# Expert tiles ordered by their index within the expert, with the self attention's first three items placed beside the last tiles

**Trace summary.** How to read it: one execution, slowest core, us unless ns; L and a number is a source line. 1 busy time by engine, 2 the same in 40 slices (tenths; PEclk the granted TensorE clock), 3 DMA queues, 4 the chain that set the end, 5 groups by cost and what they waited for, 6 DMA issues and landing times.

```text
span 1422.1 us, 37956 instructions
## 1 busy us (share of the span) xinstructions
PE 1334.1 (94%) x11646; PEld 1011.9 (71%) x11647; DVE 872.0 (61%) x2370; ACT 727.3 (51%) x2349; POOL 385.5 (27%) x907
## 2 busy tenths in 40 slices
PE   6999999995999859999999989999999999999998
PEld 4777667674889747777757667777777776676666
DVE  6899989986323257778620148888888885123200
ACT  4666666662433327677741236666666665112211
POOL 0112221222000067777420113343343432001000
PEclk9999999996999969999999999999999999999999
DMA  4111111133522110000400000000000000000000
GB/s 109 49 48 53 33 53 47 53 104 102 184 95 70 56 33 21 16 16 19 163 1 6 3 9 13 7 11 5 11 8 8 11 0 1 0 1 1 13 13 26
DMA packets 42427, 52.45 MB, mean 37 GB/s; under 512 B 4680, under 2 KB 35128, under 8 KB 42232
## 3 DMA queue, kind: packets, MB, share of 16 engines
q1 hardware_dynamic: 39288, 44.25, 10.0%
q0 software_dynamic: 3072, 7.34, 1.7%
HBM read 37.69 MB, written 13.89 MB: 36 GB/s over the span
## 4 chain that ended last, share of the span: by engine, by line
PE 60%; issue 18%; DVE 9%; POOL 8%; DMA 2%; ACT 2%; DVEq 1%; SPq 0%; POOLq 0%; ACTq 0%
PE psum L389 9%; PE psum L1526 8%; PE psum L1505 7%; PE psum L358 6%; PE psum L436 5%; PE psum L948 4%; PE psum L970 4%; PE psum L417 4%; PE psum L448 4%; PE psum L430 3%; DVE nmax L365 2%; PE psum L1284 2%; DVE work L404 2%; PE psum L301 2%; POOL work L1066 2%
## 5 line engine op out<-in xcount | busy, mean ns | idle before, releaser
L374 ACT ACTIVATE wa<-psum,nmax 112x375 f32<-112x375 f32 x512 | 286.1, 573 | 124.4 <-DVE nmax L365 122.8
L365 DVE TENSOR_REDUCE nmax<-psum 112x2 f32<-112x750 f32 x256 | 229.8, 934 | 43.2 <-PE psum L358 40.3
L389 PE MATMUL psum<-const,wa 112*125 112x112 f32 x1536 | 238.6, 282 | 4.2 <-DVE work L404 2.7
L389 PEld LDWEIGHTS psum<-const,wa 112*125 112x125 f32 x1536 | 202.9, 189 | 40.1 <-issue 17.4
L404 DVE COPY work<-psum 125x448 f32<-125x448 f32 x256 | 156.8, 614 | 7.2 <-PE psum L389 7.2
L358 PE MATMUL psum<-work 32*112 32x375 f32 x1024 | 119.2, 519 | 5.4 <-issue 3.5
L417 PEld LDWEIGHTS psum<-work 125*32 125x32 f32 x3072 | 71.0, 110 | 69.9 <-issue 43.0
L1526 PE MATMUL psum<-arena 128*112 128x256 f32 x512 | 113.6, 380 | 0.8 <-ACT arena L1515 0.6
L1526 PEld LDWEIGHTS psum<-arena 128*112 128x112 f32 x512 | 89.9, 177 | 22.8 <-issue 2.3
L1517 ACT ACTIVATE arena<-psum,cols 128x448 f32<-128x448 f32 x64 | 39.9, 633 | 128.7 <-PE psum L1526 86.6
L374 ACT ACTIVATION_READ_ACCUMULATOR wa<-psum,nmax (+1 forms) x512 | 105.0, 205 | 0.0
(11 more groups left out here) (230 smaller groups left out, 2426.5 us busy)
## 6 DMA issues: line engine op xcount, KB each, us to landing
work<-slots_x SPq DMA_DIRECT2D x35, 128.0 KB, 2.0
slots_y<-work SPq DMA_DIRECT2D x35, 128.0 KB, 1.7
arena<-in_w1e SPq DMA_DIRECT2D x16, 256.0 KB, 2.7
arena<-in_w2e SPq DMA_DIRECT2D x16, 256.0 KB, 3.2
work<-in_ctxT SPq DMA_DIRECT2D x16, 187.5 KB, 2.4
work<-in_ctx SPq DMA_DIRECT2D x16, 187.5 KB
slots_x<-arena SPq DMA_DIRECT2D x8, 352.0 KB
wa<-in_a_li SPq DMA_DIRECT2D x2, 1024.0 KB, 8.5
```

The costliest lines, as they stand in the source:

```text
L365: ve.tensor_reduce(nmax[:, 2 * p:2 * p + 2], psS[0:S, r:r + 2, 0:L], AX.X, ALU.max, negate=True).then_inc(self.mx.sem, 1)
L374: ae.activation(self.Pr[:, 2 * (p % 4) + i, :], psS[0:S, r, 0:L], ACT.Exp, bias=nmax[:, 2 * p + i:2 * p + i + 1], accum_out=sums[:, bass.d ...
L389: ins = te.transpose(bank[0:LK, i * S:(i + 1) * S], self.Pr[:, 4 * (g % 2) + r, kb * LK:(kb + 1) * LK], ident[0:S, 0:S])
```

**Old kernel.**

| what | before |
|---|---|
| median of 3 runs | 1428.17 us |
| profiled execution, its own time | 1423.91 us |
| profiled execution, span | 1422.1 us |
| PE busy | 1334.1 us (94%) |
| VectorE (DVE) busy | 872.0 us (61%) |
| ScalarE (ACT) busy | 727.3 us (51%) |
| GpSimd (POOL) busy | 385.5 us (27%) |
| DMA moved | 52.45 MB |

**Reference program.**

```python
x = x + cross_attention0(ln(x), ctx)            # 16 heads of 16
# mixture of experts on ln(x): 1792 tokens, 8 experts, the best two of each token
logits = x @ router_w.T;  top2, idx = top_k(logits, 2);  p = softmax(top2)
y_e = gelu(x @ w1[e].T + b1[e]) @ w2[e].T + b2[e]      # 256 -> 512 -> 256
x = x + sum over the two experts of p * y_e
# self attention (16 heads of 32), each with layer norms, gelu feed forward;
# then cross attention to ctx
x = x + block(ln(x), ctx)
x = x + gated_feed_forward(ln(x))               # relu, 256 -> 1024 -> 256
```

**Modification.** The tile list goes by layers: first tile 0 of every expert that needs one, then tile 1 of every expert, and so on; unneeded tiles are left out, and idle ones fill the list to 35. The list is found by a running count over 14 layers x 8 experts, a match against the tile's number on 40 partitions, and two small transposes on PE. `slots_y` gets the layout of `slots_x` (16,256 rows), so a token's row in it needs no translation. Rows that no tile writes are cleared by 16 stores of 1016 rows (1.04 MB) each, one per item of the first attention.

With this order, the rows of items 0..b lie in the first tiles of the list, and the gather of item b waits for those alone: 8, 16, 24 and 32 tiles for items 0 to 3. The gathers, sums and norms of items 0 to 2 are written into the vector and GpSimd streams beside the last tiles, and the transpose and copy of item 0 into those of PE and ScalarE, after the up part of tile 33.

```diff
+            step(ve.tensor_tensor(over.rearrange("s (i e) -> s i e", e=E),
+                                  next_slot.unsqueeze(1).broadcast_to([S, len(LAYERS), E]),
+                                  k["tile_row"][0:S, :].rearrange("s (i e) -> s i e", e=E), ALU.is_gt))
+            step(ve.tensor_tensor_scan(count, k["ones"][0:S, 0:n_], over, 0.0, ALU.mult, ALU.add))
+            step(ve.tensor_tensor(order, count, over, ALU.mult))
...
+            ve.wait_ge(*c_turned(0))
+            ve.tensor_copy(eid_row[:, :], psum[0:1, 0, 0:80]).then_inc(c_idx.sem, 1)
...
 def a0_sync(it):
...
+                n = SLOTS // B
+                se.dma_start(slots_y[bass.ds(it * n, n), :].rearrange("(p r) c -> p r c", r=8),
+                             zeros[0:n // 8, :, :]).then_inc(c_blank.sem, 16)
...
 def m_store(j, r, it):
-            se.dma_start(slots_y[bass.ds(j * P, P), :], yg[:, r, :]).then_inc(m_st[r].sem, 16)
+            se.dma_start(slots_y[bass.ds(at, P), :], yg[:, r, :]).then_inc(m_st[r].sem, 16)
...
 def moe_tensor(it):
...
+                if is_item(it, TILES // R - 1) and u == R - 2:
+                    te.wait_ge(*m_gtv(TILES - 1))
+                    u_xtr(0, ring1.place("x", 0))
...
+        def stored(b):
+            n = min(E * (((b + 1) * S - 1) // P + 1), TILES)
+            for r in range(R):
+                ge.wait_ge(*m_st[r]((n - 1 - r) // R))
...
+        def a1_front_vector(it, u):
+            if is_item(it, -1) and u == R - 2:
+                combine(0)
+                rows1_statistics(0)
+            if is_item(it, -1) and u == R - 1:
+                rows1_apply(0)
+            if is_item(it, 0) and u == 0:
+                r1.scale(ve, 0)
+                combine(1)
+                rows1_statistics(1)
+            if is_item(it, 0) and u == 1:
+                rows1_again(0)
+                rows1_apply(1)
+            if is_item(it, 0) and u == 2:
+                rows1_apply_again(0)
+                r1.scale(ve, 1)
+            if is_item(it, 0) and u == 3:
+                rows1_again(1)
+                combine(2)
+                rows1_statistics(2)
+            if is_item(it, 0) and u == 4:
+                rows1_apply_again(1)
+            if is_item(it, 1) and u == 0:
+                rows1_apply(2)
...
-                pipelined(eng, a1_tensor, B, ahead=2, behind=1)
+                pipelined(eng, a1_tensor, B, ahead=1, behind=1, peel=2)
```

More of the change, by code:

```diff
@@ L100, in constants @@
     p = np.arange(P)
+    idle = E * ROOM + P * (p[:, None] - (TILES - IDLE)) * 1.0
     parts = dict(
@@ L107, in constants @@
         powm=np.full((P, 1), -0.5), eps=np.full((P, 1), EPS),
-        iota=np.tile(np.arange(40.0), (P, 1)),
         down=np.tile(E - np.arange(float(E)), (P, 1)),
         region=np.tile(float(ROOM) * np.arange(E), (P, 1)),
-        steps=np.tile(float(P) * np.arange(B * S // P), (P, 1)))
+        tile_row=np.tile(LAYERS[:, None] * P + ROOM * np.arange(E), (P, 1, 1)).reshape(P, -1) * 1.0,
+        tile_far=(LAYERS[:, None] * P + ROOM * np.arange(E)).reshape(1, -1) - idle,
+        tile_expert=np.tile(np.arange(E), (P, len(LAYERS))) * 1.0,
+        tile_next=p[:, None] + 1.0, tile_idle=idle)
     at, where = 0, {}
@@ L124 @@
 SLOTS = E * ROOM + IDLE * P
+LAYERS = np.arange(B * S // P)
 UNROLL = 5
@@ L193, in program @@
         rows = dict(zip(ROWS, carve(first, *[(S, C)] * len(ROWS))))
-        w1e, w2e, b1e, b2e, zeros, w1r = carve(arena, (P, E, CB, F0), (P, E, F0 // P, C), (P, E, F0 // P), (P, E, C), (P, IDLE, C),
+        w1e, w2e, b1e, b2e, zeros, w1r = carve(arena, (P, E, CB, F0), (P, E, F0 // P, C), (P, E, F0 // P), (P, E, C), (P, 8, C),
                                              (P, UNROLL, CB, F0))
@@ L222, in program @@
         s_x1, s_x2 = Counter(nc, "x1", 1, 16), Counter(nc, "x2", 1, 16)
+        c_blank = Counter(nc, "blank", B, 16)
         c_zero, c_fill, c_tails = Counter(nc, "zero"), Counter(nc, "fill", 1, 16), Counter(nc, "tails", E, 16)
@@ L782, in a0_sync @@
                              t["w2e"].rearrange("e (a n p) m -> (e a) p n m", p=P, n=2)[it, :, :, :]).then_inc(s_we.sem, 16)
+                if is_first(it):
+                    se.wait_ge(c_zero.sem, 1)
+                n = SLOTS // B
+                se.dma_start(slots_y[bass.ds(it * n, n), :].rearrange("(p r) c -> p r c", r=8),
+                             zeros[0:n // 8, :, :]).then_inc(c_blank.sem, 16)
         class Chain:
@@ L800, in program @@
         (eq, cand, oh1, oh2, lg2, prod, cm, m1, m2) = carve(work, *[(S, B, E)] * 6, *[(S, B)] * 3)
[L801 to L805, removed]
+        n_ = len(LAYERS) * E
+        over, count, order, match, found = carve(wa1[:, 2048:3072], (S, n_), (S, n_), (S, n_), (40, 2, n_), (40, 2))
+        eid_row, tail = sb("eid_row", [1, 80], U32), sb("tail", [1, E], U32)
+        eid, rowid = eid_row[0:1, 0:40], eid_row[0:1, 40:80]
         c_ee, c_idx, c_tl, c_routed = (Counter(nc, x) for x in ("ee", "idx", "tail", "routed"))
+        c_found, c_turned = Counter(nc, "found"), Counter(nc, "turned")
         chain = Chain("route", ve)
         def top_two(step):
-            iota8 = k["iota"][0:S, 0:E].unsqueeze(1).broadcast_to([S, B, E])
+            iota8 = k["tile_expert"][0:S, 0:E].unsqueeze(1).broadcast_to([S, B, E])
             src = LG[:, :, :]
@@ L827, in route_vector @@
                 ve.wait_ge(*c_slot(B - 1))
[L828 to L846, removed]
+            one = k["tile_next"][0:40, :]
+            step(ve.tensor_tensor(over.rearrange("s (i e) -> s i e", e=E),
+                                  next_slot.unsqueeze(1).broadcast_to([S, len(LAYERS), E]),
+                                  k["tile_row"][0:S, :].rearrange("s (i e) -> s i e", e=E), ALU.is_gt))
@@ new lines, in route_vector @@
+            step(ve.tensor_tensor_scan(count, k["ones"][0:S, 0:n_], over, 0.0, ALU.mult, ALU.add))
+            step(ve.tensor_tensor(order, count, over, ALU.mult))
+            chain(ve.scalar_tensor_tensor(match[:, 0, :], order[0:40, :], one, k["tile_expert"][0:40, :],
+                                          ALU.is_equal, ALU.mult))
+            step(ve.scalar_tensor_tensor(match[:, 1, :], order[0:40, :], one, k["tile_far"][0:40, :],
+                                         ALU.is_equal, ALU.mult))
@@ new lines, in route_vector, with route_tensor @@
+            step(ve.tensor_reduce(found, match, AX.X, ALU.add))
+            ve.tensor_tensor(found[:, 1:2], found[:, 1:2], k["tile_idle"][0:40, :], ALU.add).then_inc(c_found.sem, 1)
+            ve.wait_ge(*c_turned(0))
+            ve.tensor_copy(eid_row[:, :], psum[0:1, 0, 0:80]).then_inc(c_idx.sem, 1)
+            ve.wait_ge(*c_idx(0))
+        def route_tensor():
+            te.wait_ge(*c_found(0))
+            for n in range(2):
+                ins = te.transpose(psum[0:1, 0, 40 * n:40 * n + 40], found[:, n:n + 1], ident[0:40, 0:40])
+            ins.then_inc(c_turned.sem, 1)
@@ L852, in step @@
                 chain.settle()
[L853 to L862, removed]
+            step(ve.tensor_copy(idx_all[:, :, :].rearrange("p k b -> p (k b)"),
+                                slot[:, :, :].rearrange("p k b -> p (k b)")))
             ve.wait_ge(c_ee.sem, 1)
@@ L980, in m_store @@
         def m_store(j, r, it):
+            at = tile_row(j)
+            if is_item(j, 0):
+                se.wait_ge(*c_blank(0))
             se.wait_ge(*m_yg(j))
-            se.dma_start(slots_y[bass.ds(j * P, P), :], yg[:, r, :]).then_inc(m_st[r].sem, 16)
+            se.dma_start(slots_y[bass.ds(at, P), :], yg[:, r, :]).then_inc(m_st[r].sem, 16)
         def load_a1(step):
@@ L987, in load_a1 @@
                 se.wait_ge(*c_routed(0))
-            for n in (2 * step, 2 * step + 1):
+            for n in ((0, 1, 2, 3), (4, 5, 6, 7))[step] if step < 2 else (step + 6,):
                 if n < len(ROWS):
@@ L1005, in moe_sync @@
                     m_load(j, r, turn_)
-                if isinstance(it, int) and 0 <= it * R + u - 1 < 7:
+                if isinstance(it, int) and 0 <= it * R + u - 1 < 8:
                     load_a1(it * R + u - 1)
@@ L1031, in moe_scalar @@
                     m_gelu(j, r, turn_)
+                if is_item(it, TILES // R - 1) and u == R - 2:
+                    u_xcopy(0, ring1.bank("x"))
         def moe_vector(it):
+            last = TILES // R - 1
             for u in range(R):
                 j, r, turn_ = tile_of(it, u, -1)
-                if has(turn_, TILES // R):
+                if is_item(it, last) or is_item(it, last - 1) and u >= R - 2:
+                    for j in {(0, R - 2): (-6, -5), (0, R - 1): (-4, -3), (1, 0): (-2, -1)}.get((it - last + 1, u), ()):
+                        m_weights(TILES + j, j % R, last)
+                elif has(turn_, TILES // R):
                     m_weights(j, r, turn_)
+                a1_front_vector(it - last, u)
                 if is_first(it) and u == 1:
@@ L1042, in moe_vector @@
                     m_bias_down(j, r, turn_)
```

(77 more changed lines are left out.)

**Predicted.** Between experts and self attention, a serial chain of last store, gather, sums and norms was taken to bound the kernel while PE idles. Terms: -16.4 + 0.5 - 2.8 - 2.4 + 1.5 = -19.6 us, so about 1408.5 us, range 1400 to 1420.

**Effect.** Slower: a run takes 22.8% more time than it did.

The kernel became slower by 22.75%: 1755.74 us (median of 4 runs, 1753.28 to 1758.56) against 1428.03 us in the same comparison, ratio 1.2275 with a 95% interval of 1.2236 to 1.2313. The forecast was 1408.5 us. The kernel before was run again for each comparison: its median is 1428.03 us here (4 runs), and 1429.70 us for the experiments (13 runs).

The account below looks back on a forecast made before the run.

Parts of the forecast that it names:

- the price of the cleared rows: Beside the first attention: 16.6 MB of clearing stores, some 3.3 us per 1.04 MB store, disturb other work by 1.5 us in all.
- The strongest way to end slower: Clearing stores hold up scatters or context loads in the first attention: 26 us, about 1434 us; slower by over 0.5%: chance 0.05.
- The gap from the last down matmul to the projections: Between experts and self attention: PE's idling goes, as item 0's work moves beside the last tiles; about 16.4 us gained.
- 0.5 us given back: Among the last tiles: cost of the transpose moved there and of vector work that delays a bias, 0.5 us.
- the 32 query and key matmuls: At the self attention's start: a PE that never stopped keeps the faster rate, 122 ns against 215 ns each; saves about 2.8 us.
- Item 0 to item 1: In the self attention, scores to scores: 15.5 us against 12.9 us later, as item 1's transposed rows come late; saves about 2.4 us.
- The shorter routing: Before the first tile: counted as nothing, because the last scatter must land before that tile is loaded anyway.
- the terms behind the tiles: After the expert tiles: 16.4 us idling, 2.8 us matmul rate and 2.4 us item 0 to item 1, less 0.5 us.

**Why the prediction was wrong.**

The forecast was 1408.5 us, a gain of about 20 us, and the kernel took 1755.74 us, 327.7 us more than before.

**The step that failed** was the price of the cleared rows. The prediction took a clearing store of 1.04 MB at some 3.3 us, from the bytes and the busy share of the whole hardware queue, and gave 1.5 us for what all 16 stores disturb. That share is a mean over 16 engines, so 3.3 us holds only for a store that is spread over all of them. This one leaves 127 partitions and occupied one engine: while PE waited, the DMA share was 0.06, about one sixteenth, at 26 GB/s, and the store's 8 KB pieces went one at a time, 306 ns apart. On one engine the 3.3 us become 16 x 3.3 = 53 us per store; the 127 pieces took about 39 us. In place of 1.5 us, the stores cost 351.9 us when they alone were put into the kernel before (1781.56 us against 1429.70 us).

**The main cause of the outcome**: in the first attention, each item's clearing store kept one DMA engine busy for about 39 us, and the next item's context load, issued behind it on the same queue, landed after 24.7 us in place of 2.4 us. PE waited some 18.8 us for it in each item (262.5 us in 14 waits), and the matmuls that followed ran at about half speed for a while (the first pair took 1.59 us, against 0.84 us in the changed kernel with its stores written from 128 partitions; granted clock 0.57 in the wait). The item went from 20.07 to 41.1 us. Thirteen such steps are 274 us. Behind the last of them SyncE was held at its issues for 77 us (the last two loads of weights, the last clearing store and a load of biases), and only then came to the clearing of tails, which the last scatters and the first loads of the experts wait for. So the way from the last context load to the first tile grew from 57.9 to 133.0 us. Together with 1.3 us at the start this makes the 350 us by which the first tile came later.

That it is the form and not the bytes was shown from two sides. With the same bytes written from 128 partitions the whole change took 1407.47 us; with the 127-partition stores alone put into the kernel before, 1781.56 us.

The Trainium skill, page "DMA: Bandwidth & Descriptors", section "Why a DMA increments its semaphore by 16 and not by 1", states that a DMA issued from SyncE runs on the largest number of engines, up to 16, that divides the slowest dimension of both sides, and names 127 partitions as a case that lands on one. The trace agrees, by its share of 0.06. The Trainium skill, same page, section "Queues, rings and completion order", states that each engine consumes descriptors in ring order. The trace agrees here too: the context load landed 24.7 us after its issue, behind a store that was issued ahead of it. The records do not name engines, so which of the 16 it was is not shown.

**The strongest way to end slower** was said to be that the clearing stores hold up scatters or context loads: 53 us if all of the stores' time is exposed, about 1434 us with half of it. That named the right stores, and the context loads were the right victims, but at 3.3 us per store where about 39 us was measured, it could not come near 1755.74 us. The scatters, which GpSimd issues on another queue, were hardly held: they landed in 3.6 us in the median, in place of 2.6 us.

**The steps that held** are read in the changed kernel with its stores written from 128 partitions, where nothing hides them:
- The gap from the last down matmul to the projections, 16.6 us in the kernel before, is gone: the down matmul ends at 499.56 us, and the projections begin at once. The prediction counted 16.4 us for this, less 0.5 us given back.
- Without the idle stretch the 32 query and key matmuls take 3.72 us in place of 6.88 us, and the way from their start to the scores 5.56 us in place of 8.53 us: -3.0 us, where 2.8 us was forecast.
- Item 0 to item 1 takes 12.29 us in place of 15.46 us: -3.2 us, where 2.4 us was forecast.
- The shorter routing was counted as nothing, and brought 0.2 us at most in these rows: from the issue of the last scatter to the first tile's transpose it takes 5.7 us with the change and 6.0 us before.

By these rows the terms behind the tiles are worth 22.9 us, where 21.1 us was forecast. The changed kernel with its stores written from 128 partitions took 1407.47 us, within about 1 us of the forecast, but that is in part luck: it gained 22.2 us against the kernel before, more than the forecast 19.6 us, from a kernel before that ran 1.5 us slower in that comparison.

**What stays open.** With the stores from 128 partitions alone, the kernel before took 1434.41 us against 1429.70 us (ratio 1.0034, 1.0007 to 1.0061), 4.7 us more where 1.5 us was forecast. But in the profiles, which differ by 5.9 us, 3.6 us of delay stand already ahead of the first clearing store, so what evenly spread cleared rows cost is not shown. The stretch from the self attention scores of item 5 to the end is 4.4 us longer in the changed kernel than before (1.7 us longer with its stores from 128 partitions); no run here shows why.

**What to carry to other kernels.**

A DMA's price is not its bytes over the queue's mean rate: first ask over how many engines it is spread (here 127 leading partitions left it on one, and 128 spread it), and read the DMA share beside the GB/s, since a flat share of about one sixteenth was one engine at work here. A transfer off the critical path that sits on one engine can delay later transfers of its queue (here the context loads), and can become the limit of the loop when its time exceeds the item's (39 us against 20 us here). When a total over a region is cut into equal parts per item (here 16,256 rows by 16), choose the cut so that the parts keep 128 partitions, and let the last part be the odd one.

**What the runs showed of the hardware that was not expected.**

- One DMA engine wrote 8 KB pieces to DRAM at 26 to 28 GB/s, one each 306 ns, about 39 us for 1.04 MB from 127 partitions; a store of 1024 KB from 128 partitions landed in 5.7 us beside other loads.
- The engine that issues is held too: SyncE took 4.9 us in the median and 9.5 us at most to issue one of the slow stores, and, at the end of the first attention, 20.6 and 18.9 us for two loads of weights and 32.7 us for a load of biases that came behind them. With the stores from 128 partitions these three issues took 0.4, 0.8 and 1.1 us. The chain of the changed kernel, with its stores from 127 partitions, shows those three:

```profile
580.47 20.64 SPq L784
601.16 18.92 SPq L786
...
625.06 32.70 SPq L2114
```

- When half of the cleared bytes were written from 127 partitions and half from 128, the kernel took 1468.85 us, and 18% of the loss was left (61 of 348 us): in these two points the damage of an overloaded engine sets in late and then grows steeply.
